# Feed-forward products moved from a stage of their own into the steps of attention

**Profile.** The page is one execution under the profiler, slowest core; times in us unless marked ns, Lnnn a source line. Parts: engine busy times, 40 slices in busy tenths (PEclk is TensorE's granted clock), DMA queues, the critical chain, the costliest instruction groups (busy, mean ns, idle before and its releaser), DMA issues. The chain is left out here.

```text
span 1435.5 us, 32537 instructions
## 1 busy us (share of the span) xinstructions
PE 1280.1 (89%) x12930; PEld 891.0 (62%) x12930; DVE 1033.0 (72%) x1648; ACT 950.3 (66%) x1658; POOL 772.0 (54%) x759
## 2 busy tenths in 40 slices
PE   3899996699989999999999999989999998589897
PEld 3787774466666666766666666666666665234343
DVE  3755643689888888989898988888899998522221
ACT  3544441688878778888887887878888886611120
POOL 0221020578777787787877777777788870001010
PEclk8999997799999999999999999999999999799999
DMA  5010104489979898999998989998999999899994
GB/s 166 31 59 30 52 8 146 76 141 193 173 145 175 145 190 157 173 173 155 191 175 152 174 162 180 174 150 168 157 178 169 158 166 159 197 201 243 209 244 93
DMA packets 566983, 218.48 MB, mean 152 GB/s; under 512 B 508721, under 2 KB 548273, under 8 KB 566193
## 3 DMA queue, kind: packets, MB, share of 16 engines
q1 hardware_dynamic: 556336, 191.75, 72.4%
q0 software_dynamic: 10496, 24.66, 7.1%
HBM read 48.57 MB, written 25.17 MB: 51 GB/s over the span
## 5 line engine op out<-in xcount | busy, mean ns | idle before, releaser
L855 DVE TENSOR_REDUCE shift_sb<-score_long 128x1 f32<-128x1024 f32 (+3 forms) x256 | 260.9, 1019 | 81.3 <-PE score_long L654 80.2
L861 DVE TENSOR_TENSOR prob_hl_sb<-prob_long_sb,prob_hl_sb 128x1024 f16<-128x1024 f32 (+3 forms) x256 | 319.3, 1247 | 0.0
L740 ACT ACTIVATE prob_long_sb<-score_long,shift_sb 128x1024 f32<-128x1024 f32 (+3 forms) x256 | 244.6, 955 | 31.4 <-DVE shift_sb L855 31.2
L748 ACT ACTIVATE prob_hl_sb<-prob_long_sb 128x1024 f16<-128x1024 f32 (+3 forms) x256 | 230.6, 901 | 0.1
L830 POOL TENSOR_TENSOR ql_sb<-qf_sb,qh_sb 128x512 f16<-128x512 f32 x124 | 145.6, 1175 | 150.4 <-ACT qh_sb L760 149.7
L651 PE MATMUL score_long<-key_hi,qh_sb 128*128 128x512 f16 (+3 forms) x512 | 177.5, 347 | 36.1 <-POOL ql_sb L830 26.5
L847 POOL TENSOR_TENSOR qf_sb<-qf_sb,rot_sb 64x512 f32<-64x512 f32 x124 | 188.8, 1522 | 9.5
L755 ACT ACTIVATE pth_short_sb<-flip 128x128 f16<-128x128 f32 (+3 forms) x256 | 111.7, 436 | 116.6 <-PE flip L664 115.7
L683 PE MATMUL acc<-ch,prob_t_sb 128*128 128x65 f16 x1664 | 177.5, 194 | 1.2 <-DMA prob_t_sb<-prob_hl_sb 1.2
L685 PE MATMUL acc<-ch,prob_t_sb 128*128 128x65 f16 x1664 | 177.8, 192 | 0.0
L684 PE MATMUL acc<-cl,prob_t_sb 128*128 128x64 f16 x1664 | 177.5, 191 | 0.0
(11 more groups left out here) (180 smaller groups left out, 3319.4 us busy)
## 6 DMA issues: line engine op xcount, KB each, us to landing
o<-o_sb SPq DMA_DIRECT2D x32, 512.0 KB, 4.6
o_nat_sb<-o SPq DMA_DIRECT2D x32, 512.0 KB, 7.0
rot_sb<-qf_sb POOLq DMA_DIRECT2D x248, 64.0 KB, 3.1
wo_sb<-wo SPq DMA_DIRECT2D x16, 512.0 KB, 4.7
wqk_sb<-wqk SPq DMA_DIRECT2D x16, 320.0 KB, 3.7
x_sb<-x SPq DMA_DIRECT2D x4, 1024.0 KB, 4.7
y<-y_sb SPq DMA_DIRECT2D x16, 256.0 KB, 2.0
prob_t_sb<-prob_hl_sb SPq DMA_TRANSPOSE x256, 4.8
```

The source lines that it names most:

```text
L740: nc.scalar.activation(prob[kind][:, s % 2, 0:width(s, kind)], score_of(s, kind), ACT.Exp, bias=shift[:, s % (2 * WIN), kind:kind + 1], sc ...
L748: nc.scalar.activation(prob_hl[:, s % NHL, 0:n], prob[LONG][:, s % 2, 0:n], ACT.Copy).then_inc(hi_ready, 1)
L855: nc.vector.tensor_reduce(shift[:, s % (2 * WIN), kind:kind + 1], score_of(s, kind), AX.X, ALU.min).then_inc(shift_ready[kind], 1)
L861: nc.vector.tensor_tensor(prob_hl[:, s % NHL, n:2 * n], prob[LONG][:, s % 2, 0:n], prob_hl[:, s % NHL, 0:n], ALU.subtract).then_inc(lo_rea ...
```

**Starting point.**

| | us |
|---|---|
| time, median of 3 runs (lowest, highest) | 1422.01 (1420.33, 1428.58) |
| the profiled execution's span | 1435.5 |
| PE busy in the span | 1280.1 (89%) |
| DVE, ACT, POOL busy in the span | 1033.0, 950.3, 772.0 |
| PE busy in 50 us, from 100, 200, 250 and 300 us on | 47.10, 35.12, 36.49, 47.96 |
| PE busy in the 150 us from 650 us on | 142.41 |
| ACT squares the output weights, first of the last stage | 7.12 from 1223.17 us on |

**Reference program.**

```python
# x: 2 x 1024 x 512 float32; 32 heads; latents of 192 (query) and 64 (key and value), 64 rotated parts
x_n = layernorm(x)
q = rms_norm(x_n @ wq_a.T, q_norm_w) @ wq_b.T            # per head 128 plain + 64 rotated
kv = x_n @ wkv_a.T                                       # 64 latent + 64 rotated key parts
kv_up = rms_norm(kv[..., :64], kv_norm_w) @ wkv_b.T      # per head k_nope 128 and v 128
scores = (q_nope . k_nope + rope(q_pe) . rope(k_pe)) / sqrt(192)
probs = softmax(where(causal, scores, min))
attn = (probs @ v).reshape(b, s, 32 * 128) @ wo.T
x12 = x_n @ w12.T + b12
ffn = (silu(x12[..., :512]) * x12[..., 512:]) @ w3.T + b3
out = x + attn + ffn
```

**Modification.**

`prepare` replaces `dense`. It forms the latents only, by products on pairs of float16, writes the turned input to DRAM as such pairs, splits the scaled feed-forward weights into pairs that stay in SBUF, and makes the first pair's query pieces. Up and down products are cut into 96 units of 12 matmuls of 256 columns, one in each attention step from the ninth on that has no other use for `proj`; silu is formed with tanh. The scale of a query piece is applied as it is copied out of `proj`, and both heads of a half are rounded in one step. `prob_hl` has three buffers instead of four. The output weights go to DRAM and are loaded again by `combine`, which takes their squares from sums made in attention.

```diff
--- before.py
+++ after.py
...
-            def chunk(n, more):
-                pe.wait_ge(w_lo, NP_UP)
-                for m in range(MT):
-                    if m >= 2:
-                        pe.wait_ge(hf_ready, MT * n + m - 1)
-                    for half in range(2):
-                        w = slice(half * FF + m * P, half * FF + (m + 1) * P)
-                        mm = three(banks[4 + 2 * (m % 2) + half][:],
...
+            pool.wait_ge(c_in, 16 * 7)
+            latents(0)
+            latents(1)
+            latents(2)
+            pool.wait_ge(t_in, 32)
+            rotate(0)
+            rotate(1)
+            pool.wait_ge(rot_add, 4)
+            query_low(0)
+            latents(3)
+            query_low(1)
 
...
+            def project(n):
+                p, c, h = n // 4, n // 2 % 2, n % 2
+                cols = slice(h * P, (h + 1) * P)
+                at = slice(p * S + c * 512, p * S + (c + 1) * 512)
+                terms = ((wh, 0, lat_hi, 0), (wh, 0, lat_lo, 0), (wl, 0, lat_hi, 0), (wh, 1, lat_hi, 1), (wl, 1, lat_hi, 1))
+                for i, (w, t, q, kind) in enumerate(terms):
+                    mm = nc.tensor.matmul(turn_k[n % 2][:], w[0][:, t, cols], q[:, kind, at], start=(i == 0), stop=(i == 4))
+                mm.then_inc(proj_mm, 1)
...
-    NHL, NPT, NPS = 4, 4, 5
+    NHL, NPT, NPS = 3, 4, 5
...
-        HIGH = {1: (0,), 2: (1,), 5: (2,), 6: (3,)}
+        HIGH = {1: (0, 1), 5: (2, 3)}
...
+        free = [s for s in range(WIN, STEPS) if piece_at(s) is None and not absorb_at(s)][:CHUNKS * UNITS]
+        unit_at = lambda s: free.index(s) if s in free else None
...
+            def unit(i):
+                q, v = i // UNITS, i % UNITS
+                if v == 0:
+                    pe.wait_ge(xc_in, 16 * (q + 1))
+                if v < 8:
+                    at = slice(v % 2 * FF + v // 2 * P, v % 2 * FF + (v // 2 + 1) * P)
+                    terms = [(w12h[:, k, at], w12l[:, k, at], xc[:, 0, k, :], xc[:, 1, k, :]) for k in range(KH)]
+                else:
+                    if v == 8:
+                        pe.wait_ge(hl_ready, 4 * (q + 1))
+                    rows, at = slice((v - 8) // 2 * P, ((v - 8) // 2 + 1) * P), slice(v % 2 * CT, (v % 2 + 1) * CT)
+                    terms = [(hh[:, m, rows], hl[:, m, rows], w3h[:, m, at], w3l[:, m, at]) for m in range(FF // P)]
+                for k, (high, low, of, of_low) in enumerate(terms):
+                    nc.tensor.matmul(proj[:, 0:CT], high, of, start=(k == 0), stop=False)
+                    nc.tensor.matmul(proj[:, 0:CT], high, of_low, start=False, stop=False)
+                    mm = nc.tensor.matmul(proj[:, 0:CT], low, of, start=False, stop=(k == len(terms) - 1))
+                mm.then_inc(unit_mm, 1)
 
...
+            def take(n):
+                act.wait_ge(ql_ready, n - 3)
                 act.wait_ge(proj_mm, n + 1)
-                nc.scalar.activation(qf[:, n // 2 % 2, n % 2, :], out, ACT.Copy).then_inc(proj_out, 1)
+                nc.scalar.activation(qf[:, n // 2 % 2, n % 2, :], proj[:], ACT.Copy,
...
+            def gate_tanh(i):
+                q, m = i // UNITS, i % UNITS // 2
+                act.wait_ge(unit_mm, i + 1)
+                if 4 * q + m >= 1:
+                    act.wait_ge(gate_ready, 4 * q + m)
+                nc.scalar.activation(tanh[:], proj[:, 0:CT], ACT.Tanh, bias=b1h[:, m:m + 1], scale=up_scale[:]).then_inc(tanh_ready, 1)
+
+            def hidden_high(i):
+                q, m = i // UNITS, i % UNITS // 2
+                act.wait_ge(hf_ready, 4 * q + m + 1)
+                nc.scalar.activation(hh[:, m, :], hf[:, m % 2, :], ACT.Copy, scale=kap[:, m:m + 1]).then_inc(hh_ready, 1)
...
+                        act.wait_ge(wo_stored[w // 2 % 2], 16 * (w // 4))
+                    nc.scalar.activation(wo_junk[:], of_out, ACT.Square, scale=kvw2[:, 0:1], accum_out=wo_sq[:, w:w + 1])
+                    nc.scalar.activation(wo_out[:, w // 2 % 2, w % 2 * H // 2:(w % 2 + 1) * H // 2], of_out, ACT.Copy,
...
+            def gate_value(i):
+                q, m = i // UNITS, i % UNITS // 2
+                dve.wait_ge(tanh_ready, 4 * q + m + 1)
+                nc.vector.tensor_scalar(tanh[:], tanh[:], 1.0, None, ALU.add).then_inc(one_ready, 1)
+                dve.wait_ge(one_ready, 4 * q + m + 1)
+                nc.vector.scalar_tensor_tensor(out=gate[:], in0=proj[:, 0:CT], scalar=b1s[:, m:m + 1], in1=tanh[:],
+                                               op0=ALU.add, op1=ALU.mult).then_inc(gate_ready, 1)
+
+            def hidden(i):
+                q, m = i // UNITS, i % UNITS // 2
+                dve.wait_ge(unit_mm, i + 1)
+                dve.wait_ge(gate_ready, 4 * q + m + 1)
+                nc.vector.scalar_tensor_tensor(out=hf[:, m % 2, :], in0=proj[:, 0:CT], scalar=b2s[:, m:m + 1], in1=gate[:],
+                                               op0=ALU.add, op1=ALU.mult).then_inc(hf_ready, 1)
+
+            def hidden_low(i):
+                q, m = i // UNITS, i % UNITS // 2
+                dve.wait_ge(hh_ready, 4 * q + m + 1)
+                nc.vector.scalar_tensor_tensor(out=hl[:, m, :], in0=hf[:, m % 2, :], scalar=kap[:, m:m + 1], in1=hh[:, m, :],
+                                               op0=ALU.mult, op1=ALU.subtract).then_inc(hl_ready, 1)
+
+            def down(i):
+                q, t, at = i // UNITS, (i % UNITS - 8) // 2, slice(i % 2 * CT, (i % 2 + 1) * CT)
+                dve.wait_ge(unit_mm, i + 1)
+                dve.wait_ge(y_init, 2 * q + t + 1)
+                nc.vector.scalar_tensor_tensor(out=y[:, t, at], in0=proj[:, 0:CT], scalar=size3[:], in1=y[:, t, at],
+                                               op0=ALU.mult, op1=ALU.add).then_inc(y_ready, 1)
+
...
+                i = unit_at(s - 1)
+                if i is not None and i % UNITS < 8 and i % 2 == 1:
+                    hidden_low(i)
+                i = unit_at(s)
+                if i is not None:
+                    if i % UNITS >= 8:
+                        down(i)
+                    elif i % 2 == 0:
+                        gate_value(i)
+                    else:
+                        hidden(i)
+
...
+            for g in range(4):
+                sp.dma_start(wo_out[:, 4 * g:4 * g + 4, :], scr["wo"][:, 4 * g:4 * g + 4, :]).then_inc(wo_in[g], 16)
...
-            nc.scalar.activation(junk[:], wo_out[:], ACT.Square, accum_out=sq[:]).then_inc(sq_ready, 1)
...
-            dense(nc, io, scr, res)
...
+            prepare(nc, io, scr, res)
...
```

More of the change, by code:

```diff
@@ L91, in dense @@
[L91 to L104, removed]
+        lat_sq, lat_size, lat_inv, lat_scale = (sb(n, [P, 1], F32) for n in ("lat_sq", "lat_size", "lat_inv", "lat_scale"))
@@ L130, in _ @@
[L130 to L133, removed]
+            load_stage(0, io["w_rope"])
+            load_x(1)
+            load_w(0)
+            for dst, src in ((sinT, "sinT"), (cosT, "cosT")):
+                sp.dma_start(dst[:], io[src]).then_inc(t_in, 16)
+            load_stage(1, io["w12n"][:, 0:4, :])
@@ new lines, in _ @@
+            load_w(1)
+            sp.wait_ge(sq_ready, 1)
+            load_stage(2, io["w12n"][:, 4:8, :])
+            sp.wait_ge(xn_ready, TC)
+            load_x(2)
+            spill(0)
+            sp.wait_ge(norms_ready, 4)
+            load_stage(3, io["w12"][:, 0:2, :])
+            sp.wait_ge(xn_ready, 2 * TC)
+            load_x(3)
+            sp.wait_ge(norms_ready, 8)
+            load_stage(4, io["w12"][:, 2:4, :])
+            spill(1)
+            spill(2)
+            sp.wait_ge(w12l_ready, 1)
@@ L135, in _, with latents @@
+            load_stage(5, io["w3"])
+            spill(3)
+            for j in range(2):
+                sp.wait_ge(xt_out[j], 64)
         @block.gpsimd
         def _(pool):
[L137 to L144, removed]
+            def latents(n):
+                pool.wait_ge(rope_ready, TC * (n + 1))
+                c, s = cos[:, TC * (n % 2):TC * (n % 2) + TC, :], sin[:, TC * (n % 2):TC * (n % 2) + TC, :]
+                ev, od = rope[:, :, 0:half], rope[:, :, half:ROPE]
@@ L154, in _ @@
[L154 to L158, removed]
+                nc.gpsimd.tensor_tensor(kn[:, :, KVL + half:KVL + ROPE], rt[:, 2], rt[:, 3], ALU.add).then_inc(rot_ready, 1)
+                pool.wait_ge(qk_ready, TC * (n + 1))
+                nc.gpsimd.tensor_copy(kn[:, :, KVL + ROPE:], kn[:, :, 0:KVL])
@@ new lines, in query_low @@
+            def query_low(k):
+                c = k % 2
+                at = slice(c * 512, (c + 1) * 512)
+                for h in range(2):
+                    pool.wait_ge(qh_ready, 2 * k + h + 1)
+                    nc.gpsimd.tensor_tensor(ql[:, h, at], qf[:, c, h, :], qh[:, h, at], ALU.subtract).then_inc(ql_ready, 1)
+            nc.gpsimd.memset(ones[:], 1.0).then_inc(c_ready, 1)
+            pool.wait_ge(c_in, 16 * 7)
+            latents(0)
+            latents(1)
+            latents(2)
@@ new lines, in up_norms @@
```

(230 more changed lines are left out.)

668 lines of the change are left out of this document (328 added, 340 removed).

**After the run.** The kernel now needs 2.4% more time.

The kernel after takes 1460.14 us (median of 4 runs, 1455.17 to 1463.81) against 1424.53 us before: a ratio of 1.0242, 95% interval 1.0191 to 1.0293. It is slower by about 36 us.

What follows compares the result with a forecast made beforehand. The prediction took the kernel to be bound by TensorE almost throughout. Its terms, -115 (first stage), +109 (attention) and +4 (last stage), summed to -2 us, so 1420 us, range 1382 to 1464.

Steps and rivals of the forecast that it cites:

- -115 us (first stage): Before the first scores: feed-forward products leave and query pieces start earlier, so scores come at 140 us instead of 255.5.
- +109 us (attention): In the attention steps: added feed-forward products, less most of a wait that goes, plus 8 us given back; 109 us more.
- +4 us (last stage): After attention: the squaring of 7.1 us goes, but 4 MB of output weights load before the first turns; 4 us more.
- The forecast's chain: First stage: ScalarE, VectorE and GpSimd, about 20 us per token group of four, two GpSimd rotations, then scaling of weights.
- Price and relief in attention: Attention: added products cost about 127 us on TensorE; most of 26.2 us of waiting for query low parts goes.
- wait for query low parts: Attention: TensorE waits 26.2 us for them; longer windows and rounding a step earlier were to remove most of it.
- the price of the products: Attention: 96 units of 12 products, starts 0.11 us apart, 1.3 us a unit, about 127 us on TensorE.
- the 8 us for units that wait for the single accumulator to be read: Attention: 8 us given back from the relief, for units held until the accumulator is read.
- The strongest way to end slower: Attention: reads queue ahead of the next minimum and exponential on ScalarE and VectorE; 48 us more, 1468 us.

**Why the prediction was wrong.**

The forecast was no change, 1420 us, as a sum of -115 us (first stage), +109 us (attention) and +4 us (last stage). The time was 1460 us, 36 us more than before: inside the range, but slower where no change was forecast.

**The main cause**: the reads of the units, not their products. A unit is the twelve feed-forward products of one step; its reads are the operations that take its sum onwards (tanh, gate, hidden parts, down sums). With all products kept and every read of them taken away the kernel took 1381 us, 79 us less than the change and 40 us less than the kernel before; with eleven of twelve products taken away and the reads kept it took 1446 us, only 14 us less. Of those 79 us, 35 (29 by the ratios to the kernel before) come from one thing, about as much as the whole loss. A gate unit's sum lies in the single accumulator until ScalarE has taken its tanh and VectorE has read it. In the steps where two query pieces are rounded, tanh stands behind both in ScalarE's queue, so the gate is read late, and TensorE's next query piece waits for the accumulator. With tanh put ahead of the pieces the kernel took 1425 us, within 0.4% of before, and TensorE's wait for the gate fell from 33 to 11 us. It waits as well for the hidden low part, the last input of the down products, which hangs on the last gate. That these waits of TensorE carry the loss, and not those of VectorE, three changes of order show (the time, and how many us less than in the change):

| | time | TensorE's waits for gate and hidden low part | VectorE's wait for tanh | length of attention |
|---|---|---|---|---|
| tanh ahead of the query pieces | 1425 | 30.1 | 24.1 | 33.7 |
| one query piece rounded in a step, not two | 1445 | 10.6 | 12.9 | 8.1 |
| gate read behind the next minima | 1454 | 0.8 | 44.9 | 0.5 |

Rounding two pieces in one step, which the change brought with it, thus costs about 8 us of attention; the rest of the 34 us came back only with tanh ahead of every piece.

**The first stage** was right in its number. A saving of 115 us was forecast, with the first scores at 140 us; they started at 138 us, and to the first minimum 114 us were saved. The forecast's chain ended with the scaling of the weights; in the trace a copy of the mask, which it did not have, comes last.

**Price and relief in attention** were right as rows, wrong as a sum. The products did start 0.11 us apart, and the wait for query low parts did go (26 to 0.4 us). Two terms failed. One is the price of the products "on the engine that bounds the step": 127 us of TensorE less the 26 us wait for query low parts, 101 us; products without reads lengthened attention by 61 us only, since they filled 41 of the 55 us in which TensorE had stood idle, not that one wait. The other, which made the kernel slower, is the 8 us for units that wait for the single accumulator to be read: the reads added 70 us, of which waits at the accumulator and for the hidden low part are 46 us in TensorE's record. Errors of -40 and +62 us partly cancelled, so attention came out at 132 us instead of 109 and looked like a small miss; that much was luck. Nor do the two prices simply add: with the reads kept and one product of twelve left, attention was already 120 us longer than before, and the other eleven products added 12 us. With the reads in this order, TensorE's work no longer set the length of a step.

**The strongest way to end slower** was the one that happened, at 1460 us where it gave 1468: reads in the in-order queues, half a microsecond for each unit beyond its products, 48 us. Taking them away shortened attention by 70 us, 0.73 us for each of 96 units. Their harm was put down to standing ahead of the next minimum and exponential; for the gate's read on VectorE that was wrong. With the gate read behind the next minima VectorE no longer stood still for tanh (47 to 2 us) and the kernel still took 1454 us. The other reads were not moved behind the minima.

**The last stage** was mis-sized: 11 us more, not 4. All of it lies ahead of the first sum of the output products, which starts 39.4 us after VectorE's last minimum over a long query tile (at 1222.5 us), where it started 27.7 us after it before (at 1205.1 us); from there to the end it is 193.4 us against 194.1. First the second profile of the kernel before, then the change (the first of the two times is the first sum):

```profile
L1015 PE MATMUL sum<-woh_sb,oT_sb x256: 376/379/634, 1232.8 to 1419.3; 128*128 128x512 f16 x128
```

```profile
L1213 PE MATMUL sum<-woh_sb,oT_sb x256: 376/379/634, 1261.9 to 1447.8; 128*128 128x512 f16 x128
```

The output weights are loaded in the same queue ahead of the first turn, and TensorE's first sum waits 23.2 us for that turn, in one piece:

```profile
1261.94 0.61 PE L1213 MATMUL sum<-woh_sb,oT_sb 128*128 128x512 f16 x1 [23.17 <-DMA oT_sb<-o_hl_sb]
```

In the kernel before, the squaring cost 11.1 us of waiting there. No run took the loads out of that queue, so that this is the cause is argued from the trace.

**What stays open**: the 44 us between tanh put first (1425 us) and no reads at all (1381 us). In the two profiles 37 us of it lie in attention. TensorE's remaining waits for the gate and the hidden low part (16 us) and VectorE's added work lie in these, and no run parts them. The other 11 us lie in the last stage, behind its first sum (191 us with tanh first, 180 us without reads), although the two kernels have the same last stage and wait alike for the first turn (23 us); there is one profile of each, and nothing here shows why.

**What to carry to other kernels.**

Work moved into the gaps of a busy engine can cost less than its duration: here products of 126 us, unread, lengthened attention by 61 us. What decided the outcome was who must read the result, and behind what that reader stands in its queue. Where a single accumulator is shared, follow one filling to its last read through every in-order queue, and put the first reader ahead of work that nobody waits for. If an expected bound is right, taking away its work must gain that time: here eleven twelfths of the products gained 14 of 115 us, which no list of waits had told. And a wait that ends is not yet time gained: 45 us of VectorE's waiting went, and the time stayed. The Trainium skill (Perfetto Trace Analysis, Matmuls) advises to rotate independent groups of matmuls through different PSUM banks, so that the reading of one overlaps the next. No run here tried a second bank; the trace shows 33 us of waiting at the one accumulator that query pieces and units share.

**What the runs showed of the hardware.**

- The added 1 in the gate, an operation on 128x256 float32 in SBUF, took between 0.38 and 1.78 us in the kernel after (median 0.45), and its median was 0.31 us with the gate read behind the minima. The same form thus takes different times on VectorE; in the trace one that took 1.30 us began within a GpSimd operation, but no run tested that as the cause.
- Tanh beside the exponentials costs no load of a table: no load stands before any of the 32 tanh operations (0.56 us each). The Trainium skill (ScalarE: Activation LUTs, Table sets: the hidden batching unit) puts exponential and tanh in one set; the trace agrees, with one load of 1.28 us at the start of attention.
- In the shortened first stage TensorE was busy for 26.85 us of the 50 us from 100 us on, and its granted clock averaged 0.68 of full speed there, a mix of its two levels of 1.2 and 2.4 GHz, against 1.00 in the same 50 us of the kernel before, with 47.10 us busy. The products of 512 columns in the first scores, at 138 to 140 us, start 0.43 us apart; the same products at 728 us start 0.22 us apart.
